# Attention stage of a graph network: one-hots made by ScalarE, and the sums of one group woven between the steps of the next

## The diff under test

VectorE's program for the stage becomes three streams (scores and scalings, sums, sort) that a fixed list weaves: the sums of group n stand between the score steps and scalings of group n + 1. ScalarE makes the one-hots too, as the relu of one minus the distance, and its turned one-hots and score rows of group n + 2 follow the exponential of group n. The three target terms behind the first are added by TensorE in PSUM, in two products more per tile. The fetch has one bank where it had two, the sums seven where they had six. Tile numbers are loaded behind the first two scalings. Drains become waits on semaphores. `weave` is in the kernel already:

The diff, without the end of the sort's step, whose drains become semaphores in the same way:

```diff
--- before.py
+++ after.py
@@ -37,7 +37,7 @@
 R = 8
 SL = 64
 DS = 64
-BANKS = 6
+BANKS = 7
 
 
 class Shared:
@@ -1132,20 +1132,22 @@
         minus_p = sb("at_minus_p", [P, 1], F32)
         hot_t = sb("at_hot_t", [P, G, 128], BF16)
         zs = sb("at_zs", [128, G, H], F32)
-        own = sb("at_own", [128, G, H], F32)
         diff = sb("at_diff", [128, G, H], F32)
         near = [sb(f"at_near{u}", [P, G, 4 * H], BF16) for u in range(2)]
-        p_f = [ps(f"at_p_f{k}", [128, 512]) for k in range(2)]
+        minus_node = sb("at_minus_node", [128, G], F32)
+        p_f = ps("at_p_f", [128, 512])
         p_a = [ps(f"at_p_a{k}", [128, 512]) for k in range(BANKS)]
+        f = p_f[:, 0:2 * H * G].rearrange("p (g s) -> p g s", g=G)
         s_gath = [sem(f"at_s_gath{u}") for u in range(3)]
         s_wide = [sem(f"at_s_wide{u}") for u in range(2)]
         s_p, s_dist = sem("at_s_p"), sem("at_s_dist")
-        s_near, s_hot, s_hot_t, s_fetch, s_diff, s_exp, s_msg, s_agg, s_acc = (sem("at_" + x) for x in (
-            "s_near", "s_hot", "s_hot_t", "s_fetch", "s_diff", "s_exp", "s_msg", "s_agg", "s_acc"))
+        s_near, s_hot, s_hot_t, s_fetch, s_zs, s_diff, s_exp, s_msg, s_agg, s_acc = (sem("at_" + x) for x in (
+            "s_near", "s_hot", "s_hot_t", "s_fetch", "s_zs", "s_diff", "s_exp", "s_msg", "s_agg", "s_acc"))
         parts = [(q, list(range(4 * q, min(4 * q + 4, G)))) for q in range((G + 3) // 4)]
         NQ = len(parts)
         keys = [sb(f"at_keys{u}", [128, FS], F32) for u in range(2)]
-        s_keys, s_local, s_left = sem("at_s_keys"), sem("at_s_local"), sem("at_s_left")
+        s_keys, s_local, s_left, s_step = sem("at_s_keys"), sem("at_s_local"), sem("at_s_left"), sem("at_s_step")
+        s_minus, s_apart = sem("at_s_minus"), sem("at_s_apart")
         steps = sum(LOCAL)
         with m.block() as block:
             @block.gpsimd
@@ -1187,128 +1189,147 @@
                     act.activation(hot_t[:, :, :].rearrange("p g e -> p (g e)"), wide[n % 2][:, :], ACT.Relu, bias=m.ones[0:P, 0:1],
                                    scale=-1.0).then_inc(s_hot_t, 1)
 
-                def score_rows(n, u):
+                def score_rows(n):
 
                     if n >= 2:
                         act.wait_ge(s_fetch, n - 1)
                     tiles = tiles_of(nc, mybir.EngineType.Activation, m.tile_dst, n)
                     for g in range(G):
-                        act.copy(near[u][:, g, :], m.terms[:, bass.ds(tiles[g], 1), :].rearrange("p o w -> p (o w)")
+                        act.copy(near[n % 2][:, g, :], m.terms[:, bass.ds(tiles[g], 1), :].rearrange("p o w -> p (o w)")
                                  ).then_inc(s_near, 1)
 
+                def one_hot(n):
+
+                    if n >= 1:
+                        act.wait_ge(s_apart, n)
+                    act.activation(minus_node[:, :], node_f[:, n * G:n * G + G], ACT.Copy, scale=-1.0).then_inc(s_minus, 1)
+                    act.wait_ge(s_minus, n + 1)
+                    for q, gs in parts:
+                        if n >= 2:
+                            act.wait_ge(s_agg, (n - 2) * G + gs[-1] + 1)
+                        for g in gs:
+                            ins = act.activation(hot[n % 2][:, g, :], m.count_p[:, :], ACT.Abs, bias=minus_node[:, g:g + 1])
+                    ins.then_inc(s_apart, 1)
+                    act.wait_ge(s_apart, n + 1)
+                    for q, gs in parts:
+                        part = hot[n % 2][:, gs[0]:gs[-1] + 1, :].rearrange("p g j -> p (g j)")
+                        act.activation(part, part, ACT.Relu, bias=m.ones[:, 0:1], scale=-1.0).then_inc(s_hot, 1)
+
                 act.wait_ge(s_p, 1)
-                for n in range(3):
+                for n in range(2):
                     distance(n)
-                    score_rows(n, n % 2)
-                    if n < 2:
-                        one_hot_turned(n)
-
+                    score_rows(n)
+                    one_hot_turned(n)
                 for n in range(NG):
                     act.wait_ge(s_diff, n + 1)
                     act.activation(rows[n % 3][:, :, C:TW], diff[:, :, :], ACT.Exp).then_inc(s_exp, 1)
+                    one_hot(n)
                     if n + 2 < NG:
+                        distance(n + 2)
+                        score_rows(n + 2)
                         one_hot_turned(n + 2)
-                    if n + 3 < NG:
-                        distance(n + 3)
-                        score_rows(n + 3, (n + 3) % 2)
 
             @block.vector
             def _(dve):
-                def one_hot(n, v, gs):
-
-                    k = len(gs)
-                    dve.tensor_tensor(hot[v][:, gs[0]:gs[0] + k, :], m.count_p[:, :].unsqueeze(1).broadcast_to((128, k, P)),
-                                      node_f[:, bass.ds(n * G + gs[0], k)].unsqueeze(2).broadcast_to((128, k, P)),
-                                      ALU.is_equal).then_inc(s_hot, 1)
-
-                for n in range(2):
-                    for q, gs in parts:
-                        one_hot(n, n, gs)
+                def scale_rows(n, q):
+                    gs = parts[q][1]
+                    part = rows[n % 3][:, gs[0]:gs[-1] + 1, :]
+                    dve.tensor_tensor(part[:, :, 0:C].rearrange("p g (h f) -> p g h f", h=H),
+                                      part[:, :, 0:C].rearrange("p g (h f) -> p g h f", h=H),
+                                      part[:, :, C:TW].unsqueeze(3).broadcast_to((128, len(gs), H, D)),
+                                      ALU.mult).then_inc(s_msg, 1)
+
+                def row_work():
+                    for n in range(NG):
+                        if n >= 1:
+                            dve.wait_ge(s_zs, 3 * n)
+                        dve.wait_ge(s_fetch, n + 1)
+                        dve.wait_ge(s_gath[n % 3], (n // 3) * (16 * G) + 16 * G)
+                        dve.tensor_tensor(zs[:, :, :], rows[n % 3][:, :, C:TW], f[:, :, H:2 * H], ALU.add).then_inc(s_zs, 1)
+                        yield
+                        dve.wait_ge(s_zs, 3 * n + 1)
+                        dve.scalar_tensor_tensor(out=zs[:, :, :], in0=zs[:, :, :], scalar=0.2, in1=zs[:, :, :],
+                                                 op0=ALU.mult, op1=ALU.max).then_inc(s_zs, 1)
+                        yield
+                        dve.wait_ge(s_zs, 3 * n + 2)
+                        dve.tensor_tensor(diff[:, :, :], zs[:, :, :], f[:, :, 0:H], ALU.subtract).then_inc(s_diff, 1)
+                        yield
+                        dve.tensor_tensor(smax[:, :], smax[:, :], zs[:, :, :].rearrange("p g h -> p (g h)"), ALU.max
+                                          ).then_inc(s_zs, 1)
+                        yield
+                        dve.wait_ge(s_exp, n + 1)
+                        scale_rows(n, 0)
+                        scale_rows(n, 1)
+                        numbers[n % 2] = tiles_of(nc, mybir.EngineType.DVE, m.tile_dst, n)
+                        yield
+                        for q in range(2, NQ):
+                            scale_rows(n, q)
+                            yield
+
+                def edge_work():
+                    for n in range(NG):
+                        tiles = numbers[n % 2]
+                        for g in range(G):
+                            if n * G + g > 0:
+                                dve.wait_ge(s_acc, n * G + g)
+                            dve.wait_ge(s_agg, n * G + g + 1)
+                            row = acc[:, bass.ds(tiles[g], 1), :].rearrange("p o w -> p (o w)")
+                            dve.tensor_tensor(row, row, p_a[(n * G + g) % BANKS][0:P, 0:TW], ALU.add).then_inc(s_acc, 1)
+                            yield
 
                 def local_sort():
                     dve.wait_ge(s_keys, 16)
-                    at = 0
+                    at, done = 0, 0
                     for ph in LOCAL:
                         for b in range(ph - 1, -1, -1):
-                            exchange(dve, keys[at], keys[1 - at], 1 << b)
-                            dve.drain()
+                            j = 1 << b
+                            i = keys[at][:, :].rearrange("p (k two j) -> p k two j", two=2, j=j)
+                            o = keys[1 - at][:, :].rearrange("p (k two j) -> p k two j", two=2, j=j)
+                            if done > 0:
+                                dve.wait_ge(s_step, done)
+                            dve.tensor_tensor(o[:, :, 0, :], i[:, :, 0, :], i[:, :, 1, :], ALU.min)
+                            yield
+                            dve.tensor_tensor(o[:, :, 1, :], i[:, :, 0, :], i[:, :, 1, :], ALU.max).then_inc(s_step, 1)
+                            done += 1
                             at = 1 - at
                             if b > 0:
                                 yield
...
-                sorter = local_sort()
-                due = lambda n: min(max(n - 2, 0), steps + 1)
-
-                def step(n, w, lap):
```

(119 more changed lines are left out.)

## The computation

```python
proj = (x @ Wp.T).reshape(-1, H, FO)
scores_src = jnp.sum(proj * a_src, axis=-1)
scores_trg = jnp.sum(proj * a_trg, axis=-1)
s = scores_src[src] + scores_trg[trg]
s = jax.nn.leaky_relu(s, negative_slope=0.2)
s = s - jnp.max(s)
exp_s = jnp.exp(s)
denom = jax.ops.segment_sum(exp_s, trg, num_segments=N)
attn = exp_s / (denom[trg] + 1e-16)
weighted = proj[src] * attn[:, :, None]
out = jax.ops.segment_sum(weighted, trg, num_segments=N)
```

## Where the time went without the edit

| | |
|---|---|
| time, median of 3 runs | 7322.94 us (7316.89 to 7328.35) |
| the profiled execution's own time | 7308.07 us |
| its span | 7306.3 us |
| busy: PE, DVE, ACT, POOL | 5257.3 (72%), 5148.3 (70%), 1896.9 (26%), 3426.4 us (47%) |
| DMA over the span | 704.52 MB, mean 96 GB/s |
| the stage's products with the one-hots | from 1149.6 to 3275.3 us |

### Its profile

How to read it: one execution, slowest core, us unless ns; L and a number is a source line. 1 busy time by engine, 2 the same in 40 slices (tenths; PEclk the granted TensorE clock), 3 DMA queues, 4 the chain that set the end, 5 groups by cost and what they waited for, 6 DMA issues and landing times. The chain is left out here.

```text
span 7306.3 us, 87370 instructions
## 1 busy us (share of the span) xinstructions
PE 5257.3 (72%) x25217; PEld 3666.9 (50%) x25217; DVE 5148.3 (70%) x11724; ACT 1896.9 (26%) x4599; POOL 3426.4 (47%) x3444
## 2 busy tenths in 40 slices
PE   5887773555555555542989978888899899984992
PEld 2446662333333443331664434444778777873661
DVE  6767777888888877767647768777776776764333
ACT  0334442222222332222414401000222222222220
POOL 0000006777777777760000066666677777755005
PEclk8999996777777777776989989999899999985996
DMA  2100004454555555553713333223333333352223
GB/s 87 41 30 1 1 4 117 124 123 123 125 126 126 134 132 129 131 105 104 217 34 130 133 100 87 84 84 90 89 96 97 97 100 95 99 121 96 63 64 120
DMA packets 368589, 704.52 MB, mean 96 GB/s; under 512 B 62713, under 2 KB 231946, under 8 KB 361099
## 3 DMA queue, kind: packets, MB, share of 16 engines
q0 software_dynamic: 164352, 455.61, 24.7%
q1 hardware_dynamic: 203765, 243.32, 10.0%
HBM read 546.83 MB, written 151.87 MB: 96 GB/s over the span
## 5 line engine op out<-in xcount | busy, mean ns | idle before, releaser
L2091 POOL DMA_INDIRECT ag_rows<-table,row_src x1612 | 1591.5, 987 | 1643.7 <-POOLq L2977 934.0
L1160 POOL DMA_INDIRECT at_rows<-table,row_dst x1612 | 1634.4, 1014 | 490.9 <-issue 446.8
L1326 PE MATMUL at_p_a<-at_rows,at_hot 128*125 128x264 f32 x3224 | 1131.8, 509 | 1004.8 <-issue 972.5
L1326 PEld LDWEIGHTS at_p_a<-at_rows,at_hot 128*125 128x125 f32 x3224 | 705.0, 244 | 1192.4 <-issue 1052.9
L1289 DVE TENSOR_TENSOR acc<-acc,at_p_a 125x264 f32 x1612 | 687.4, 426 | 244.2 <-PE at_p_a L1326 101.0
L2201 DVE TENSOR_TENSOR mo_prod<-mo_far,mo_twice 125x256 f32<-125x256 f32 x1600 | 580.2, 419 | 51.2 <-issue 44.7
L2463 PE MATMUL mo_p_e<-ag_rows,ag_hot 128*125 128x256 f32 x1612 | 466.0, 413 | 168.4 <-DVE acc L2300 97.8
L1112 POOL PARTITION_ALL_REDUCE sb_top<-sb_top x1 | 0.4, 397 | 1108.5 <-DVE sb_top L1083 1108.5
L1276 DVE TENSOR_TENSOR at_rows<-at_rows 128x1024 f32<-128x1024 f32 x496 | 496.7, 1022 | 21.9 <-ACT at_rows L1208 21.6
L2300 DVE TENSOR_TENSOR acc<-acc,mo_p_e 125x256 f32 x806 | 336.9, 418 | 240.4 <-PE mo_p_e L2463 93.4
L2463 PE MATMUL mo_p_m<-ag_rows,ag_hot 128*125 128x256 f32 x1612 | 468.8, 415 | 48.1 <-DVE acc L2300 47.0
(11 more groups left out here) (516 smaller groups left out, 9594.9 us busy)
## 6 DMA issues: line engine op xcount, KB each, us to landing
at_wide<-node_t SPq DMA_DIRECT2D x124, 406.2 KB
moe_in<-ones SPq DMA_DIRECT2D x8, 6272.0 KB, 47.2
table<-rt_row SPq DMA_DIRECT2D x50, 1000.0 KB
at_rows<-table,row_dst POOLq DMA_INDIRECT x1612
ag_rows<-table,row_src POOLq DMA_INDIRECT x1612, 2.8
acc<-moe_in SPq DMA_DIRECT2D x105, 128.0 KB, 2.1
moe_out<-acc SPq DMA_DIRECT2D x105, 128.0 KB, 1.7
table<-row SPq DMA_DIRECT2D x50, 128.9 KB
```

The costliest lines, as they stand in the source:

```text
L1160: pool.indirect_dma_start(out=rows[n % 3][:, g, :], out_offset=None, in_=m.table0, in_offset=bass.IndirectOffsetOnAxis(ap=row_i[:, n * G + ...
L1326: pe.matmul(p_a[k % BANKS][0:P, 0:TW], hot[n % 2][:, g, :], rows[n % 3][:, g, :], start=True, stop=True).then_inc(s_agg, 1)
L2091: pool.indirect_dma_start(out=rows[:, i % RING, j, :], out_offset=None, in_=m.table1, in_offset=bass.IndirectOffsetOnAxis(ap=row_i[:, 2 * ...
```

## Measured

The edit cost 1.5% of the run time.

The changed kernel takes 7429.69 us (median of 4 runs, 7427.99 to 7432.64), beside 7319.91 us (4 runs) of the kernel before: a ratio of 1.015, with a 95% interval of 1.0135 to 1.0164. It is 110 us slower. The profiled execution took 7430.04 us, with a span of 7428.3 us.

The account below looks back on a forecast made before the run. VectorE was taken to bound the first 66 groups or so, then GpSimd's gathers: 1,612 x 1.265 us is 2,039 us, about 2,050 with lead-in and tail, some 80 us less, giving 7,243 us, range 7,205 to 7,290.

Parts of the forecast that it names:

- VectorE sheds work and falls under the gathers: Attention stage: VectorE loses some 2.3 us a group plus about 1 us, leaving near 13 us busy, perhaps 15 with gaps.
- VectorE bounds the stage while the sort runs: Attention stage before the change: VectorE bounds the first 66 groups or so, at 17.3 us a group.
- The 17.3 us a group: Attention stage while the sort is woven in: 13 gathers a group at 75 in 100 us, with VectorE taken as bound.
- The gathers are left alone by the change, at 1.265 us each: Attention stage: GpSimd's unchanged gathers become the next bound; 1,612 x 1.265 us is 2,039 us.
- The pace after the sort, 80 in 100 us: Attention stage once the sort is over: gathers run at 16.25 us a group, the pace the stage should come to.
- ScalarE has room for the one-hots: Attention stage: the one-hots add 5 to 6.5 us to ScalarE, making 11 to 12.5 us a group, under 16.
- A ring of waits within a group: Attention stage: VectorE, ScalarE, TensorE wait in a ring; an 18 us lap ends near 7,400 us; slower overall given 0.08.

## Afterwards

### Why the prediction was wrong

The main cause of the 110 us: the stage runs at the pace of GpSimd's gathers, before and after, and the changed order of VectorE's work holds the gathers longer. A gather that starts while a 1.2 us VectorE operation on two f32 operands in SBUF runs (a scaling, a step of the sort) ends 0.82 us after that operation has ended, instead of 0.95 us after its own start, unless it started within some 0.03 us of the operation's start. The gathers' busy time rose from 1634.4 to 1749.4 us, by 115.0 us, with the same 1,612 gathers and no wait for a buffer. With three small operations added just ahead of the third scaling of each group, so that it starts behind a gather's start and not ahead of one, the kernel took 7373.1 us, 57 us less than the changed one (50 us by the two ratios to the kernel before, which took 7308.1 us beside it and 7319.91 us beside the changed one), and the gathers' busy time fell by 78.5 us.

- **VectorE sheds work and falls under the gathers.** Right. The one-hots, the copy and the two sums went, and VectorE then waited 455.4 us for gathered rows, where it had waited 74.1 us.
- **VectorE bounds the stage while the sort runs.** Wrong. VectorE waited for other engines for only some 65 us there, but the gathers were never stopped either: the longest gap ahead of one was 0.3 us in the whole stage. The 17.3 us a group (75 gathers in 100 us) were already the gathers' pace, with holds. With three buffers between them, a busy VectorE does not show that it sets the pace; a wait ahead of a gather would show it, and there was none.
- **The gathers are left alone by the change, at 1.265 us each.** This is the step that failed. Their pitch is 1.25 us only when nothing holds them; it was 1.319 us before on the mean (2124.2 us over 1,611 distances) and became 1.390 us (3366.0 - 1126.4 = 2239.6 us). Lengths of 1.28 and 1.95 us among gathers of 0.95 us stood in the timeline of the kernel before, each beside a scaling; the prediction reckoned with none of that. The pace after the sort, 80 in 100 us, was taken for the gathers' own and for one that the change cannot touch, though the scalings only happened to stand well there: after the sort the gathers were held by 27 us in all before the change, and by 75 us after it.
- **Where the holds come from.** They rose from 110 to 226 us: 73 us more in the scalings and 39 us more in the sort. In both kernels the third scaling stands at one place against the gathers in most groups. Before, it started 0.4 to 0.6 us after a gather had started in 122 of 124 groups, and held the next gather, in the groups where it did, for some 0.3 us; after the change it starts some 0.9 us after one in 100 of 124 groups, runs 1.2 us, and holds the next gather for some 0.7 us. That the place is so regular after the change because VectorE starts each group's scores when the last row of the group lands fits its 108 waits for rows, but is argued and not shown. The new order set these places; that another start would be better was shown for the third scaling only.
- **ScalarE has room for the one-hots.** Right: 3.87 and 2.21 us a group, 6.1 us, within the 5 to 6.5 us forecast. With most of them left out the kernel still took 7422.5 us.
- **A ring of waits within a group was named as the way to 7,400 us.** The time came out near there, but by another way: no gather waited for a buffer, with the scalings left out the gathers took 145.8 us less and the kernel 146 us less, and with VectorE's work lengthened by the three operations ahead of the third scaling it became faster.

The Trainium skill, page "SBUF — State Buffer", section "Who interferes with whom", says that a VectorE instruction with two inputs in SBUF contends with a GpSimd instruction that reads SBUF. The traces agree for the scalings (0.82 us behind their end, in 221 gathers before and 226 after), the sort's steps and the small score steps with both inputs in SBUF. For the one-hots of the kernel before, which read an f32 and a bf16 operand from SBUF, no run here decides it: the 14 gathers that started inside one with over 0.25 us left went free, but all started within 0.006 us of its start, where a scaling held none either.

### What to carry to other kernels

Before an engine is relieved, look at the stream that would be the next bound and ask whether its own length is fixed: here equal gathers of 0.95 us with some of 1.3 to 2.0 us among them were the sign that another engine stretches them. Where long VectorE operations with both inputs in SBUF meet gathers issued by GpSimd, where they start counts: 0.65 us of added work ahead of one of them, in each group, made the stage end 82 us earlier. Such places move together: with the same work added ahead of the first scaling as well, the first scalings held 42 us where they had held 88, but the third ones 101 where they had held 81, and the kernel took 7431.7 us, no less than the changed one. So the sum of holds has to be measured again after each step.

### What was not expected of the hardware

- A gather that starts inside a scaling with over 0.25 us left ends 0.82 us after the scaling's end (8 in 10 of the held ones within 0.815 to 0.822 us), whatever was left of it; of two scalings back to back (2.35 us) only the one in which it starts holds it. The 16 and 6 gathers that started within 0.03 us of a scaling's start were not held.
- Sums with one operand in PSUM (0.43 us) held none of 355 gathers. Where the operands lie decides it at one shape too: of gathers that started 0.045 us or more into a 128x104 operation of VectorE with at least 0.16 us left, over six traces, all 76 in those with both inputs in SBUF were held, and none of the 84 in those with one input in PSUM. Other properties (type, operation) were not tried by themselves.
- A stage that ended 82 us earlier gave some 25 us back later, in the relational stage of an otherwise equal kernel, at a mean granted clock of 0.91 and 0.94 instead of 0.93 and 0.96.
